# Level-0 probabilities transposed compactly on VectorE and spread block-diagonally by ScalarE

## The diff under test

Level-0 probabilities (256 columns for each of the two heads e) are transposed by one VectorE instruction over 128 partitions into a compact buffer smT, in place of four instructions over 32 partitions that wrote the diagonal blocks of AT. ScalarE then copies the four diagonal blocks for each e from smT into AT, which now has two copies by the parity of the group. The copies (`spread`) stand in ScalarE's list after the evacuations of the step's values and before the evacuation of the products of the step before. Unit 4 of the pooled levels gets a buffer AC of its own. To make room, den becomes a view of hP and the scratch for dynamic DMA is set to 8192.

```diff
@@ -157,11 +157,13 @@
         mx = sb("mx", [P, 2, UNITS * 2])
         rs = sb("rs", [P, UNITS, HEADS])
         rs_done = sb("rs_done", [P, UNITS, HEADS])
-        AT = sb("AT", [P, 2, 5 * 2, P])
+        AT = sb("AT", [P, 2, 2, 2 * TT, P])
+        AC = sb("AC", [P, 2, 2, P])
         MG = sb("MG", [P, 2, 2, P + 64])
+        smT = sb("smT", [P, 2, 2 * TT * 32])
         YT = sb("YT", [P, 8, SEQ])
         YN_h, YN_l = (sb("YN_" + n, [P, 8, SEQ // 2], F32R) for n in "hl")
-        den = sb("den", [HEADS, SEQ])
+        den = hP[0][0:HEADS, :, :].rearrange("p k n -> p (k n)")
         rows = sb("rows", [P, 4, D])
         xr = sb("xr", [P, TT, D])
         x2 = sb("x2", [P, TT, D])
...
@@ -273,6 +275,7 @@
         s_sc, s_mk, s_mx, s_sb_, s_ex = ([sem(f"s_{n}{i}") for i in range(2)] for n in ("sc", "mk", "mx", "sb", "ex"))
         s_rs, s_rsd = sem("s_rs"), sem("s_rsd")
         s_at = sem("s_at")
+        s_tr, s_sp = sem("s_tr"), sem("s_sp")
         s_y = sem("s_y")
         s_ye = sem("s_ye")
         s_woh, s_wol = sem("s_woh"), sem("s_wol")
...
@@ -489,7 +492,8 @@
 
             rstd(0, mv1, rstd1, s_mv1, s_ve1, s_rs1)
             nc.gpsimd.memset(zrow[:, :], 0.0).then_inc(s_b0, 1)
-            nc.gpsimd.memset(AT[:, :, :, :], 0.0).then_inc(s_b0, 1)
+            nc.gpsimd.memset(AT[:, :, :, :, :], 0.0).then_inc(s_b0, 1)
+            nc.gpsimd.memset(AC[:, :, :, :], 0.0).then_inc(s_b0, 1)
             nc.gpsimd.memset(MG[:, :, :, :], 0.0).then_inc(s_b0, 1)
             nc.gpsimd.memset(rs[:, :, :], 0.0).then_inc(s_b0, 1)
             nc.gpsimd.memset(ones[:, :], 1.0).then_inc(s_b0, 1)
@@ -693,6 +697,20 @@
                 piece = PIECES[level]
                 nc.scalar.activation(sm[:, e, piece], sm[:, e, piece], ACT.Exp).then_inc(s_ex[level], 1)
 
+            def spread(b, g):
+
+                step = b * GROUPS + g
+                if some(2 * step - 2):
+                    act.wait_ge(s_y, 2 * step - 2)
+                if isinstance(step, int) and step == 0:
+                    act.wait_ge(s_b0, 7)
+                for e in range(2):
+                    act.wait_ge(s_tr, 2 * step + e + 1)
+                    for quad in range(4):
+                        q = slice(quad * 32, (quad + 1) * 32)
+                        nc.scalar.activation(AT[q, g % 2, e, :, q], smT[q, e, :].rearrange("p (n r) -> p n r", r=32),
+                                             ACT.Copy).then_inc(s_sp, 1)
+
             def results(b, g):
 
                 step = b * GROUPS + g
@@ -764,6 +782,7 @@
                             high_wqkv(3)
                         if g == GROUPS - 1 and following(b):
                             evac_x(b + 1)
+                        spread(b, g)
                     elif g == 0 and tail(b):
                         exps(BATCH * GROUPS - 1, 1, 0)
                         exps(BATCH * GROUPS - 1, 1, 1)
@@ -941,7 +960,8 @@
             def products(b, g):
 
                 step = b * GROUPS + g
-                pe.wait_ge(s_at, 24 * step + 24)
+                pe.wait_ge(s_sp, 8 * step + 8)
+                pe.wait_ge(s_at, 16 * step + 16)
                 pe.wait_ge(s_pe, job(b, g, 6) + 1)
                 if some(2 * step):
                     pe.wait_ge(s_ye, 2 * step)
@@ -951,10 +971,10 @@
                             val = V[:, g % 2, u, (2 * c + e) * DH:(2 * c + e + 1) * DH]
                             row = pY[e * DH:(e + 1) * DH, c, :]
                             if u < TT:
-                                dst, src = row[:, u * P:(u + 1) * P], AT[:, e, 2 * u + c, :]
+                                dst, src = row[:, u * P:(u + 1) * P], AT[:, g % 2, e, 2 * u + c, :]
                             elif u == TT:
                                 dst = row.rearrange("p (n r s) -> p n r s", r=32, s=2)[:, :, 16:32, 1]
-                                src = AT[:, e, 2 * u + c, :]
+                                src = AC[:, e, c, :]
                             else:
                                 dst, src = row.rearrange("p (n s) -> p n s", s=4)[:, :, 3], MG[:, e, c, 0:P]
                             last = mm(dst, val, src, start=(u == 0), stop=(u == UNITS - 1),
@@ -1220,16 +1240,17 @@
                     dve.wait_ge(s_ex[level], 2 * step + e + 1)
                     tiles = sm[:, e, PIECES[level]].rearrange("p (u c r) -> p u c r", c=2, r=32)
                     v.tensor_reduce(rs[:, units, 4 * g + e:4 * g + e + 3:2], tiles, AX.X, ALU.add).then_inc(s_rs, 1)
+                    if level == 0:
+                        if some(8 * step):
+                            dve.wait_ge(s_sp, 8 * step - 4 + 4 * e)
+                        v.transpose(smT[:, e, :], sm[:, e, PIECES[0]]).then_inc(s_tr, 1)
+                        continue
                     if some(2 * step):
                         dve.wait_ge(s_y, 2 * step)
                     for quad in range(4):
                         q = slice(quad * 32, (quad + 1) * 32)
                         flat = sm[q, e, :].rearrange("p (n r) -> p n r", r=32)
-                        if level == 0:
-                            v.transpose(AT[q, e, 0:2 * TT, quad * 32:(quad + 1) * 32],
-                                        flat[:, 0:2 * TT, :]).then_inc(s_at, 1)
-                            continue
-                        v.transpose(AT[q, e, 2 * TT:, quad * 32:(quad + 1) * 32],
+                        v.transpose(AC[q, e, :, quad * 32:(quad + 1) * 32],
                                     flat[:, 2 * TT:2 * TT + 2, :]).then_inc(s_at, 1)
                         if quad < 2:
                             dst = MG[q, e, :, quad * 64:(quad + 1) * 64].rearrange("p c (n r) -> p c n r", r=32)[:, :, :, 16:32]
...
@@ -1662,7 +1683,7 @@
         "consts": c,
         "sel": sel,
     }
-    nc = bacc.Bacc("TRN2", target_bir_lowering=False, num_devices=1)
+    nc = bacc.Bacc("TRN2", target_bir_lowering=False, num_devices=1, dynamic_dma_scratch_size=8192)
     args = [nc.dram_tensor(n, v.shape, F32, kind="ExternalInput").ap() for n, v in arrays.items()]
     out = nc.dram_tensor("out", (TOKENS, D), F32, kind="ExternalOutput").ap()
     build(nc, *args, out)
```

More of the change, by code:

```diff
@@ L233, in build @@
                  + [wout_sb[:, i * TT:(i + 1) * TT, :].rearrange("p t n -> p (t n)") for i in range(2)]
-                 + [AT[:, :, :, :].rearrange("p a b n -> p (a b n)")[:, i * TT * D:(i + 1) * TT * D] for i in range(2)]]
+                 + [AT[:, :, :, :, :].rearrange("p s a b n -> p (s a b n)")[:, i * TT * D:(i + 1) * TT * D] for i in range(2)]]
         y_high = [work[:, 4 * TT * D:5 * TT * D].rearrange("p (t n) -> p t n", n=D), x_sb[:, :, :]] + [
@@ L374, in _ @@
                 sp.dma_start(dst, src).then_inc(s_late, 16)
-            sp.wait_ge(s_b0, 6)
+            sp.wait_ge(s_b0, 7)
             sp.dma_start(xs_dram[EXPERTS * CAP:SLOTS, :], zrow[:, :]).then_inc(s_zeros, 16)
@@ L1418, in _ @@
             low_wqkv(1)
-            dve.wait_ge(s_b0, 6)
+            dve.wait_ge(s_b0, 7)
             def keep_sums(b):
```

## The program it belongs to

```python
for lvl, (ql, kl, vl) in enumerate(qkvs):
    nb = ql.shape[1] // BLOCK            # BLOCK = 16
    ...
    if lvl == 0:
        S = jnp.einsum('bnid,bnjd->bnij', ql, kl)
        S = jnp.where(jnp.triu(jnp.ones((BLOCK, BLOCK), bool), 1), neg_max, S)
        S = S - S.max(-1, keepdims=True)
        A = jnp.exp(S)
        y = jnp.einsum('bnij,bnjd->bnid', A, vl).reshape(B, pad_to_len, DIM_HEAD)
        Av = A.sum(-1).reshape(B, pad_to_len)
    else:
        ...                              # odd blocks attend to the block before them
    Ysum = Ysum + jnp.where(keep[None, :, None], y, 0.0)
    Asum = Asum + jnp.where(keep[None, :], Av, 0.0)
out = Ysum / (Asum + EPS)[..., None]
...
h = _layernorm(x, axis=-1) * (1 + ca) + sa
x = x + ga * _L0_attn_ref(h, L0_attn_w_qkv, L0_attn_w_out, L0_attn_b_out)
```

## Where the time went without the edit

| what | before |
|---|---|
| median of 3 runs | 1487.15 us (1486.45 to 1491.12) |
| span of the profiled execution | 1489.8 us |
| TensorE matmuls busy | 1238.2 us (83%) |
| TensorE weight loads busy | 1130.5 us (76%) |
| VectorE busy | 949.7 us (64%) |
| ScalarE busy | 424.4 us (28%) |
| GpSimd busy | 584.3 us (39%) |
| chain that ended last, by engine | TensorE 59%, VectorE 28%, issue 6%, GpSimd 4% |

### Profiler output for the unedited kernel

How to read it: one execution, slowest core, us unless ns; L and a number is a source line. 1 busy time by engine, 2 the same in 40 slices (tenths; PEclk the granted TensorE clock), 3 DMA queues, 4 the chain that set the end, 5 groups by cost and what they waited for, 6 DMA issues and landing times.

```text
span 1489.8 us, 39579 instructions
## 1 busy us (share of the span) xinstructions
PE 1238.2 (83%) x14456; PEld 1130.5 (76%) x14457; DVE 949.7 (64%) x2408; ACT 424.4 (28%) x725; POOL 584.3 (39%) x694
## 2 busy tenths in 40 slices
PE   5988898798789789779979453999999999999930
PEld 4876886687677678668868353999999999999930
DVE  5888889778788698698797744333333333333336
ACT  2443332323323323323423112222222222222200
POOL 3441545444453452543444204013414414415735
PEclk9999998899899989889889766999999999999965
DMA  5210030030120110210200322121221211213328
GB/s 185 91 48 2 2 112 12 2 121 1 52 72 2 62 62 2 80 43 2 80 30 3 106 99 75 36 94 35 100 71 58 100 65 63 98 38 102 117 87 255
DMA packets 70213, 99.23 MB, mean 67 GB/s; under 512 B 6544, under 2 KB 62496, under 8 KB 68816
## 3 DMA queue, kind: packets, MB, share of 16 engines
q1 hardware_dynamic: 51472, 58.25, 12.3%
q0 software_dynamic: 8256, 29.76, 5.9%
q10 hardware_dynamic: 10368, 9.44, 1.8%
HBM read 60.55 MB, written 36.88 MB: 65 GB/s over the span
## 4 chain that ended last, share of the span: by engine, by line
PE 59%; DVE 28%; issue 6%; POOL 4%; ACT 1%; DMA 1%; POOLq 0%; DVEq 0%; ACTq 0%; SPq 0%
PE pM L1109 11%; PE pA L1096 9%; PE pS L1096 9%; PE pY L960 5%; PE pA L876 5%; DVE AT L1229 5%; PE pA L893 4%; PE pM L996 4%; PE pY L1120 3%; DVE AT L1232 2%; DVE big L1256 2%; DVE den L1254 2%; DVE sm L1212 2%; PE pS L898 2%; PE pM L986 2%
## 5 line engine op out<-in xcount | busy, mean ns | idle before, releaser
L876 PE MATMUL pA<-hT_h,big 128*128 128x512 f32 x512 | 177.3, 418 | 20.1 <-issue 16.0
L1564 DVE TENSOR_TENSOR YT<-pS,YT 128x704 f32<-128x704 f32 x72 | 64.2, 892 | 200.6 <-ACT YT L818 200.6
L674 ACT ACTIVATE work<-pA 128x512 f32<-128x512 f32 x224 | 130.1, 592 | 202.0 <-PE pA L876 178.5
L1109 PE MATMUL pM<-big,hT_h 128*128 x864 | 160.4, 286 | 6.1 <-issue 4.1
L1096 PE MATMUL pA<-big,hC_h 128*128 x576 | 147.4, 338 | 1.1 <-DVE hC_l L1551 1.1
L1109 PEld LDWEIGHTS pM<-big,hT_h 128*128 128x128 f32 x864 | 134.9, 189 | 12.2 <-issue 10.1
L1096 PE MATMUL pS<-big,hC_h 128*128 x576 | 139.4, 324 | 0.0
L876 PEld LDWEIGHTS pA<-hT_h,big 128*128 128x128 f32 x512 | 101.1, 198 | 46.8 <-issue 20.0
L1229 DVE STREAM_TRANSPOSE AT<-sm 32x256 f32<-32x256 f32 x256 | 111.2, 434 | 26.5 <-PE pY L960 20.2
L1109 PE MATMUL pM<-big,hT_l 128*128 x432 | 121.4, 281 | 0.0
L694 ACT ACTIVATE sm<-sm 128x128 f32<-128x128 f32 (+1 forms) x128 | 45.4, 362 | 259.8 <-DVE sm L1212 259.6
(11 more groups left out here) (213 smaller groups left out, 3010.1 us busy)
## 6 DMA issues: line engine op xcount, KB each, us to landing
expert_rows<-zrow SPq DMA_DIRECT2D x8, 1152.0 KB
YT<-dispatched_rows SPq DMA_DIRECT2D x72, 128.0 KB, 2.1
expert_rows<-YT ACTq DMA_DIRECT2D x72, 128.0 KB, 1.7
work<-w POOLq DMA_DIRECT2D x6, 1408.0 KB, 7.2
x_sb<-x SPq DMA_DIRECT2D x8, 512.0 KB, 6.9
xr<-x SPq DMA_DIRECT2D x8, 512.0 KB, 4.6
rows<-mod_rows SPq DMA_DIRECT2D x8, 512.0 KB, 5.3
x_after_attention<-x SPq DMA_DIRECT2D x8, 512.0 KB, 3.3
```

Of the source, the lines that this page charges most:

```text
L674: nc.scalar.activation(dst, src, ACT.Copy).then_inc(s_pe, 1)
L876: last = mm(pA[:, (KD + 7 * g + i) % 2, :], still, moving, start=(k == 0 and m == 0), stop=(k == KD - 1 and m == 2))
L1109: last = mm(pXY[:, 1, 0:D], still, moving, start=(c == 0 and m == 0), stop=(c == FC - 1 and m == 2))
L1564: v.tensor_tensor(hh[:, :, :], p13[1][:, :, 0:FF // 2], gg[:, :, :], ALU.mult).then_inc(s_mu, 1)
```

## Forecast, written ahead of the run

No engine alone was taken to bound the kernel; TensorE idles mostly in a ring through VectorE and ScalarE. Per sequence 7.5 us gained against 2.5 lost nets 5, 40 over eight: 1487 to 1447, stated as 1450 us, range 1424 to 1482.

## Timing with the edit

Change in run time: +4.9%.

The changed kernel takes 1561.86 us (median of 4 runs, 1560.68 to 1563.13) against 1488.71 us for the kernel before on the same chip: a ratio of 1.0489 with a 95% interval of 1.0465 to 1.0514. It is 73 us slower.

A forecast was written before the change was run, and what follows sets the result against it.

The forecast's parts named there:

- VectorE saves 2.6 us per group: VectorE's level-0 transposes: two instead of eight per group, 434 ns each, removing 2.6 us per group, 10.4 us per sequence.
- ScalarE's copies take 0.36 us each, 2.9 us per group: ScalarE's eight added 32x256 copies per group: estimated from exponentials of 128 and 256 columns, 11.6 us per sequence.
- 7.5 us per sequence come back to TensorE: TensorE's waits on VectorE: 3.5, 2 and 2 us regained per sequence, as VectorE has less work.
- the three waits that it counted on: TensorE's waits per sequence: 3.5 us for split reciprocal sums, 2.0 for masked scores, 3.1 for an evacuation behind VectorE's exponentials.
- the largest term, 3.5 us for the reciprocals: TensorE's wait for split reciprocal sums (L1258): all 3.5 us regained, as VectorE reaches them about 3.5 us earlier.
- 2.5 us per sequence in the second group, through YN_h: Second group: copies put 2.9 us before YN_h and the next queries' evacuations; TensorE, with two PSUM buffers, feels about 2.5.
- The strongest way to be slower: All four groups: copies hold back evacuations, TensorE waits 2.9 us each, 11.6 against 7.5 gained; near 1520 us.
- A chance of 0.12 for slower: Whole kernel: probability 0.12 given to a slower result, against 0.82 for faster and 0.06 for within 0.3%.
- the forecast 40: Whole kernel: net gain of 5 us per sequence, 40 us over eight sequences.

## Looking back

### Why the prediction was wrong

The prediction was 1450 us, some 40 us faster; the kernel took 1562 us, 73 us more than before. Three steps failed: the gain counted on TensorE's waits for VectorE did not come, the hold-up of the evacuations by the copies was put at 2.5 us in one group of each sequence where it cost 6.6 us of waiting per sequence, and the slower clock and the place of VectorE's loop had no term.

**The main cause of the loss is the place of the copies in ScalarE's list.** The change puts eight copies of 414 ns, 3.3 us in one piece, ahead of the next group's evacuations, and the piece starts only when VectorE has transposed. TensorE projects into two PSUM buffers and stops once both are full. Its waits for the evacuations of queries and keys went from 1.6 to 53.1 us, 6.6 us per sequence. With the same copies put two by two behind those evacuations, in ScalarE's idle time, these waits are back at 1.6 us and the kernel takes 1485.1 us, 0.9964 times the kernel before (0.9945 to 0.9983) where the changed kernel takes 1.0489 times. With the copies left in place but cut to 32 columns (226 ns each, most of the probabilities left out) it takes 1519.3 us, 1.0209 times.

**A second cause, unforeseen, is where VectorE's loop lies in its program.** The shorter code before the loop moved its start from instruction 478 to 430, and at the loop's start VectorE now stands still, for 4.42 us in one case, before its first instruction; the queue that loads instructions moved 40 packets instead of 18. TensorE's wait for hC_l, the low part of the pooled inputs, which VectorE makes right behind that place, rose from 1.0 to 16.5 us. With 48 instructions put ahead of the loop, so that it starts at 478 again, the idle time (17.2 us in all) is gone, the wait is down to 1.6 us, the queue moves 21 packets, and the kernel takes 1543.4 us instead of 1561.9 (1.0349 times the kernel before instead of 1.0489). The Trainium skill ("Runtime: NRT & Kernel Launch", section "Instruction fetch mechanics") says that instructions are held in two blocks of 16 KiB, 256 instructions each, and that a jump to a place outside them has to wait for a load. By that rule the loop of the changed kernel would lie across three blocks, and the loops that start at 478 across two, if 37 to 81 instructions are loaded ahead of the program. The packets and the idle time agree with the rule; the number ahead of the program was not measured.

**The ledger.** From before to after the span of the profiled executions grew by 69.2 us (1489.8 to 1559.0). TensorE's waits for evacuations of queries and keys grew by 51.5 us (1.6 to 53.1) and those for hC_l by 15.5 us. The same 14456 matmuls were busy for 21.5 us longer (1238.2 to 1259.7). All other waits together are 69.2 - 88.5 = -19.3 us; among them are TensorE's waits for MG, transposed probabilities of the pooled levels (6.4 us before, none after), and for YN_l, the low part of the divided results (15.6 to 9.4).

**The clock was lower behind the waits.** The granted clock was 1.00 (2.4 GHz) while TensorE worked ahead of a wait of 3.91 us, 0.50 (1.2 GHz) for 5.43 us of work behind it, and 1.00 again after these. The three stretches, with the clock third from the right:

```profile
610.50:613.56 3.06, 3.06 (x20) 2.17 (x12) 1.58 (x5) 1.95 (x5) 0.00 (x0) 1.00 0.03 5
617.47:622.90 5.43, 5.43 (x13) 4.27 (x14) 5.17 (x17) 1.03 (x2) 1.26 (x2) 0.50 0.01 2
622.90:626.00 3.10, 3.10 (x28) 3.10 (x27) 2.05 (x11) 0.99 (x3) 2.24 (x3) 1.00 0.00 0
```

The Trainium skill ("TensorE: Matmul & The Clock Gate", section "Part 1: The HAM clock gate") calls the low clock the default, from which activity releases the engine; the three rows agree. Over the whole run the mean clock was 0.897 instead of 0.909. The prediction had no term for it. With the copies moved the clock is 0.918 and TensorE's busy time 1226.3 us. No run separates the clock from the waits ahead of it.

**Step by step:**

- *VectorE saves 2.6 us per group.* Right. One transpose over 128 partitions takes 432 ns, as one over 32 did (434 ns); the whole saving is 111.2 - 27.6 = 83.6 us, 2.6 us in each of 32 groups.
- *ScalarE's copies take 0.36 us each, 2.9 us per group.* Too small: 414 ns and 3.3 us. The estimate averaged exponentials of 128 and 256 columns, where the copies have 256; the exponentials of 256 columns alone took 417 ns in the kernel before.
- *7.5 us per sequence come back to TensorE.* Wrong. This is the step that failed on the side of the gain. Over the run the three waits that it counted on were 21.3 us (reciprocals), 14.5 us (masked scores) and 21.3 us (the evacuation behind the exponentials) before, 57.1 us in all, and are 24.5 + 13.4 + 17.6 = 55.5 us after. With the copies moved and the loop shifted, and so without the two losses, they are 19.6 + 13.4 + 25.1 = 58.1 us. VectorE met other waits first: for ScalarE's exponentials 33.5 us before, 93.4 us after and 106.7 us with these two edits; for the projection ahead of the residual 1.8, 33.2 and 32.9 us. A share of the chain of waits that goes through an engine says who was last, not how far behind the next one was.

The rows show this for the largest term, 3.5 us for the reciprocals. In the kernel before, the first exponential of the pooled levels ended at 538.38 us and VectorE read it at 538.93 us, so with that exponential where it was VectorE could have come 0.55 us earlier and no more. Further on in the same work, the cast of the reciprocals took 4.59 us. In order of time: the slots that the router gives the tokens, the exponential and VectorE's read of it, the cast, and an addition of GpSimd (POOL):

```profile
536.75 0.17 DVE L1377 CAST slot<-posf 128x8 int32<-128x8 f32 x1
...
538.07 0.31 ACT L694 ACTIVATE sm<-sm 128x128 f32<-128x128 f32 x1
...
538.93 0.28 DVE L1222 TENSOR_REDUCE rs<-sm 128x4 f32<-128x128 f32 x1
...
547.70 4.59 DVE L1256 CAST big<-den 16x512 fp32r<-16x512 f32 x1
...
551.96 0.81 POOL L503 TENSOR_TENSOR qC<-work 128x256 f32<-128x256 f32 x1
```

The same places with the copies moved and the loop shifted:

```profile
533.43 0.17 DVE L1403 CAST slot<-posf 128x8 int32<-128x8 f32 x1
...
538.69 0.28 DVE L1247 TENSOR_REDUCE rs<-sm 128x4 f32<-128x128 f32 x1 [3.00 <-ACT sm L698]
...
547.47 1.55 DVE L1282 CAST big<-hP 16x512 fp32r<-16x512 f32 x1
...
548.69 0.79 POOL L507 TENSOR_TENSOR qC<-work 128x256 f32<-128x256 f32 x1
```

The cast ended 15.5 to 15.9 us after the start of the slot instruction, in each of the six middle sequences of the kernel before, of the changed one and of the four variants measured. In between GpSimd issues its eight indirect transfers and makes three additions, and the cast ended 0.3 us after the last of these gave way to qC. So the traces put the end of the cast, and with it that of TensorE's wait, down to GpSimd, whenever VectorE came to the cast; no run moved GpSimd's work alone. In the changed kernel the slots were no earlier (6.17 us after the score matmuls ahead of the second group, 5.85 before), since VectorE waited 3.7 us for the router's exponentials, which ScalarE took behind the eight copies.

- *Against it, 2.5 us per sequence in the second group, through YN_h (the high part of the divided results, copied by ScalarE).* The mechanism was right and the size was not: in that group TensorE waits 3.9 us, in the first group 1.7 us more, and the clock comes on top. The sum counted the copies alone; they also had to wait for the first transpose, and began at 611.52 us, 0.8 us after the divided results that YN_h needs were done.
- *The strongest way to be slower: TensorE waits for the evacuations in all groups, near 1520 us.* This is the side that came true, in two of the four groups of the sequence read above, and it still fell short of 1562 us: it held neither VectorE's loop (18 us by the shift) nor the slower clock (TensorE was busy for 21.5 us longer).
- *A chance of 0.12 for slower* was too low for a change that puts 106 us of work and a new wait for VectorE ahead of the evacuations that feed TensorE. ScalarE's mean load of 33.5 us in 108.2 us does not tell how late the work behind the copies may come.

**What of the gain is real.** With both faults mended the kernel takes 1478.5 us, 0.9911 times the kernel before (0.9876 to 0.9945): about 13 us, a third of the forecast 40. No run isolates where these come from. The traces point at the path through GpSimd. Counted from the start of the score matmuls ahead of the second group (530.90 and 530.06 us), the slots come 2.5 us earlier (3.37 instead of 5.85 us), since the level-0 transposes stood ahead of them in VectorE's list, and TensorE goes on from its wait for the reciprocals 2.4 us earlier (20.22 instead of 22.65 us). Six sequences of this would be 14.6 us, an estimate. The wait itself is no shorter, 3.95 us instead of 3.52, as TensorE comes to it earlier too.

### What to carry to other kernels

Before work is given to an engine with spare time, look at what stands behind it in that engine's list and at how many PSUM buffers the engine that it feeds has: cut up and put into the idle times between evacuations, the copies left the kernel no slower than it had been, and in one block ahead of them they cost some 77 us more. Before time taken off an engine is counted as gained, look at what it would wait for next, in the wait right behind the place; if that ended just before, the gain stops there. Where instructions of one shape take very different times, as the cast did, see what the other engines do beside them. And when a loop's code or the code ahead of it changes length, compare the idle time at the loop's first instruction and the packets of the instruction queue.

### What the runs showed of the hardware

- A transpose of 256 columns takes as long over 128 partitions (432 ns) as over 32 (434 ns).
- A ScalarE copy of 32 partitions takes 414 ns with 256 columns and 226 ns with 32. Eight times the columns cost less than twice the time.
- Adding 48 instructions that do nothing ahead of a loop of 302 made a kernel 18 us faster: 17.2 us of idle time at the loop's start went, and 19 of 40 packets of the instruction queue. TensorE stands still in a like way in the kernel before: 3.4 to 4.9 us in each of four sequences, put down to issue, ahead of the projection of queries and keys. No run tried to take that away.
- A VectorE cast of 16x512 took 415 to 4955 ns in the kernel before. It took 0.41 us in the first and the last sequence, where no addition of GpSimd ran beside it. In the other six it ended 0.3 us after GpSimd's three additions in a row had given way to the next, in the kernel before, the changed one and the four variants. GpSimd's indirect transfers beside it did not lengthen it (843.78 us: 0.41 us). The means (3597 ns before, 2840 ns in the changed kernel, 1202 ns with the copies moved and the loop shifted) differ by when the cast began in that stretch.
- VectorE's subtraction of 128x128 took 0.29 us at 620.47 us, and 1.91 and 1.75 us at 597.81 and 600.40 us in the kernel before, where each ended 0.15 us after a TENSOR_TENSOR of GpSimd of 128x1024.
